# A two-layer attention kernel: products cut in halves, ten evictions moved to VectorE, the first shift in the bias, new job tables

**Profiler page.** The page is one execution under the profiler, slowest core; times in us unless marked ns, Lnnn a source line. Parts: engine busy times, 40 slices in busy tenths (PEclk is TensorE's granted clock), DMA queues, the critical chain, the costliest instruction groups (busy, mean ns, idle before and its releaser), DMA issues.

```text
span 822.0 us, 17919 instructions
## 1 busy us (share of the span) xinstructions
PE 749.1 (91%) x6751; PEld 244.5 (30%) x6751; DVE 550.6 (67%) x1186; ACT 760.8 (93%) x856; POOL 64.0 (8%) x84
## 2 busy tenths in 40 slices
PE   8888889999999899998999999999998789999997
PEld 6222222332322223232332223232232222323332
DVE  7887886667784587666685766846877376377322
ACT  3999899999999999999999999999988799899996
POOL 4111100000020100101011010101001000000000
PEclk9999999999999999999999999999999999999999
DMA  3817336302535025430265114460253402402500
GB/s 105 182 41 178 76 95 177 95 2 77 143 74 134 14 78 142 115 93 22 109 137 140 33 53 133 94 162 9 96 129 88 119 2 106 102 1 79 142 14 14
DMA packets 45933, 73.99 MB, mean 90 GB/s; under 512 B 7344, under 2 KB 23344, under 8 KB 45712
## 3 DMA queue, kind: packets, MB, share of 16 engines
q1 hardware_dynamic: 44032, 67.21, 32.0%
q0 software_dynamic: 1744, 5.44, 2.1%
q10 hardware_dynamic: 64, 0.10, 0.0%
HBM read 36.84 MB, written 35.65 MB: 88 GB/s over the span
## 4 chain that ended last, share of the span: by engine, by line
PE 56%; ACT 22%; DVE 11%; issue 8%; DMA 1%; SPq 1%; DVEq 0%; POOL 0%; ACTq 0%
PE ps_pv L1004 23%; ACT probs L823 21%; PE ps_s L985 13%; PE ps_misc L848 7%; PE ps_misc L844 7%; PE ps_misc L849 5%; PE ps_misc L837 2%; DVE pv_sb L1535 1%; ACT ff_out L775 1%; SPq L510 0%; DVE stat L1078 0%; DMA thirds_dram<-qk_thirds 0%; DMA k_ab<-thirds_dram 0%; DVE xn L1116 0%; DVE qk_thirds L1289 0%
## 5 line engine op out<-in xcount | busy, mean ns | idle before, releaser
L823 ACT ACTIVATE probs<-ps_s 128x1024 f32<-128x1024 f32 x768 | 724.5, 1055 | 29.2 <-PE ps_s L985 28.3
L1004 PE MATMUL ps_pv<-probs,v_aug 128*32 128x512 f32 x3072 | 409.8, 605 | 9.0 <-ACT probs L823 4.5
L985 PE MATMUL ps_s<-q_ab,k_ab 32*128 32x512 bf16 x896 | 88.6, 385 | 27.9 <-ACT probs L823 24.6
L985 PE MATMUL ps_s<-q_c,k_c 32*128 32x512 f32 (+1 forms) x640 | 80.9, 494 | 21.5 <-ACT probs L823 20.1
L1004 PEld LDWEIGHTS ps_pv<-probs,v_aug 128*32 128x32 f32 x3072 | 61.3, 108 | 100.5 <-issue 76.7
L848 PE MATMUL ps_misc<-h_hi,k_w 128*128 128x512 f32 x192 | 87.8, 457 | 0.4 <-DVE tmp L1299 0.3
L1239 DVE CAST h_hi<-ff_out 128x512 fp32r<-128x512 f32 x64 | 27.3, 427 | 89.2 <-ACT ff_out L775 85.7
L849 PE MATMUL ps_misc<-h_lo,k_w 128*128 128x512 f32 x192 | 75.8, 395 | 0.0
L985 PEld LDWEIGHTS ps_s<-q_ab,k_ab 32*128 32x128 bf16 x896 | 22.7, 91 | 165.0 <-ACT probs L823 136.3
L1535 DVE STREAM_TRANSPOSE pv_sb<-ps_pv 128x512 f32<-128x512 f32 x48 | 34.4, 717 | 54.0 <-PE ps_pv L1004 52.0
L985 PEld LDWEIGHTS ps_s<-q_c,k_c 32*128 32x128 f32 (+1 forms) x640 | 30.7, 181 | 120.6 <-ACT probs L823 99.1
(11 more groups left out here) (167 smaller groups left out, 595.2 us busy)
## 6 DMA issues: line engine op xcount, KB each, us to landing
parts_dram<-qk_parts SPq DMA_DIRECT2D x38, 256.0 KB, 3.2
parts_dram<-qk_parts SPq DMA_DIRECT2D x16, 512.0 KB, 2.8
q_c<-parts_dram SPq DMA_DIRECT2D x32, 256.0 KB, 5.1
k_c<-parts_dram SPq DMA_DIRECT2D x32, 256.0 KB, 7.2
thirds_dram<-qk_thirds SPq DMA_DIRECT2D x42, 192.0 KB, 2.8
q_ab<-thirds_dram SPq DMA_DIRECT2D x56, 128.0 KB, 3.0
k_ab<-thirds_dram SPq DMA_DIRECT2D x56, 128.0 KB, 3.3
thirds_dram<-qk_thirds SPq DMA_DIRECT2D x28, 128.0 KB, 2.7
```

Source lines behind the costliest of these rows:

```text
L823: nc.scalar.activation(probs[:, U.slot(s), 2 * half:2 * half + 2], ps_s[:, 2 * pair:2 * pair + 2], ACT.Exp, bias=0.0 if U.first else -SCAL ...
L985: ins = nc.tensor.matmul(ps_s[:, bank, :], k[row:row + n, slot, c * P:(c + 1) * P], q[row:row + n, slot, :], start=True, stop=True)
L1004: ins = nc.tensor.matmul(ps_pv[32 * j:32 * j + 32, :], v_aug[:, U.v, c, a:a + 32], probs[:, U.slot(s), j, :], start=c == 0 and not odd, st ...
```

**Starting point.**

| | before |
|---|---|
| median of 3 runs | 824.66 us |
| the profiled execution | 823.92 us, its span 822.0 us |
| TensorE (PE) busy | 749.1 us, 91% |
| ScalarE (ACT) busy | 760.8 us, 93% |
| VectorE (DVE) busy | 550.6 us, 67% |
| granted clock of TensorE | 0.996 |
| chain that ended last | PE 56%, ACT 22%, DVE 11%, issue 8% |

**Task.**

```python
xn = _layernorm(x)
# layer 0: two softmax maps of each head, their difference normalised
a1 = softmax(q1 @ k1.T * 4 ** -0.5) @ v ; a2 = softmax(q2 @ k2.T * 4 ** -0.5) @ v
o = a1 - lam * a2
o = o * rsqrt(mean(o * o) + EPS) * subln_w * (1.0 - LAMBDA_INIT)
x = x + (o @ W_proj + b_proj) + (mx_quantize(xn) @ mx_quantize(weight).T + bias)
xn = _layernorm(x)
# layer 1: rotated q and k
a = softmax(rot(q) @ rot(k).T * 8 ** -0.5) @ v
h = relu(s0 * (concat([xn, -xn]) @ pm(k0))) * 2
h = relu(s1 * (h @ pm(k1))) * 2
x = x + a @ w_proj + s2 * (h @ pm(k2))     # pm: True -> 1, False -> -1
```

**Patch.** Projections, value products and output products may be split into two jobs of two tiles each (`HALVES`, names with `_a`): the first half frees no bank and nobody takes it. Ten ReLU banks (`DIRECT`) are taken by VectorE straight from PSUM, in two instructions, in place of ScalarE. The exponentials of the first two units have the constant shift as their bias as all others do; the shift rows of `q_c` are cleared by DMAs that need only `shifts` zeroed, and in the branch that data with large norms take, VectorE adds the shift. The first operands are made in another order (q, k, q), and TensorE's 16 transposes that do no work ahead of the first step are gone. In steps 2 and 10 of a unit TensorE's jobs stand ahead of the product with the values, not behind it. All tables are new; of them the loop's, for sequences 2 to 5, is shown.

```diff
-WARM_AGAIN = 16
...
-             project0="dve", project1="dve", ff0="act", ff1="act", ff1_b="act", ff2="act", ff2_b="act", ff_t="dve",
+             project0="dve", project1="dve", ff0="act", ff1_b="act", ff2_b="act", ff_t="dve",
-PE_ONLY = ("ff1", "ff2")
+HALVES = ("q0_a", "k0_a", "v0_a", "q1_a", "k1_a", "v1_a", "quant_mm_a", "project0_a", "project1_a")
+PE_ONLY = ("ff1", "ff2", *HALVES)
+DIRECT = (("ff0", 1, 0), ("ff0", 2, 0), ("ff0", 3, 0), ("ff0", 4, 0), ("ff0", 5, 0), ("ff0", 6, 1), ("ff1_b", 0, 2), ("ff1_b", 6, 3), ("ff1_b", 7, 1), ("ff1_b", 7, 3))
-            ("fast", 0, "q", 0), ("fast", 0, "q", 1), ("fast", 0, "k", 0), ("q0", 0), ("k0", 0), ("exact0", 0)]
-FAST = (("q", 0), ("q", 1), ("k", 0), ("k", 1))
+            ("fast", 0, "q", 0), ("fast", 0, "k", 0), ("fast", 0, "q", 1), ("q0", 0), ("k0", 0), ("exact0", 0)]
+FAST = (("q", 0), ("k", 0), ("q", 1), ("k", 1))
-OWN_BANK = {("fast", 0, "q", 0): 4, ("fast", 0, "q", 1): 2, ("fast", 0, "k", 0): 5, ("q0", 0): None}
+OWN_BANK = {("fast", 0, "q", 0): 4, ("fast", 0, "k", 0): 2, ("fast", 0, "q", 1): 5, ("q0", 0): None}
...
 LOOP = [
-    {0: [("ff0", -1, 0)], 1: [("take", -2, "C", 1), ("ff0", -1, 1)], 2: [("q1", -1)], 4: [("rope", -1, "q", 0)],
-     5: [("rope", -1, "q", 1), ("regroup", -2, "C", 1), ("k1", -1), ("out_t1", -2), ("rope", -1, "k", 0)],
-     7: [("rope", -1, "k", 1), ("ff0", -1, 2)], 8: [("take", 0, "A", 0), ("v1", -1)], 10: [("qk_norm1", -1)],
-     11: [("regroup", 0, "A", 0), ("ff0", -1, 3)], 12: [("project1", -2)], 13: [("exact1", -1), ("ff1", -1, 0, 0),
-     ("ff1", -1, 0, 1), ("ff1", -1, 0, 2), ("ff1_b", -1, 0)], 14: [("ff1", -1, 1, 0), ("norm0", 1, 0), ("ff1", -1, 1, 1),
-     ("norm0", 1, 1)], 15: [("norm0", 1, 2), ("ff1", -1, 1, 2), ("ff1_b", -1, 1)]},
-    {0: [("ff1", -1, 2, 0), ("ff1", -1, 2, 1), ("norm0", 1, 3), ("take", 0, "A", 1)], 1: [("norm0", 1, 4), ("ff1", -1, 2, 2),
-     ("ff1_b", -1, 2)], 2: [("regroup", 0, "A", 1), ("x_t0", 1)], 4: [("quant", 1, 0), ("q0", 1)], 5: [("quant", 1, 1),
-     ("quant", 1, 2), ("quant", 1, 3)], 6: [("ff1", -1, 3, 0), ("ff1", -1, 3, 1), ("quant", 1, 4)], 7: [("ff1", -1, 3, 2),
-     ("ff1_b", -1, 3)], 9: [("take", 0, "B", 0), ("k0", 1), ("quant", 1, 5)], 11: [("quant", 1, 6)], 12: [("bias", 1)],
-     13: [("quant_mm", 1)], 14: [("exact0", 1)], 15: [("regroup", 0, "B", 0), ("ff2", -1, 0)]},
-    {0: [("take", 0, "B", 1)], 1: [("ff2", -1, 1)], 2: [("regroup", 0, "B", 1), ("ff2", -1, 2)], 3: [("ff2_b", -1),
-     ("combine", 0, 0)], 4: [("v0", 1), ("combine", 0, 1), ("combine", 0, 2)], 5: [("combine", 0, 3), ("combine", 0, 4)],
-     7: [("ff_t", -1), ("combine", 0, 5), ("out_t0", 0)], 9: [("take", -1, "C", 0), ("project0", 0), ("regroup", -1, "C", 0)],
-     10: [("norm1", 0, 0)], 11: [("norm1", 0, 1), ("norm1", 0, 2)], 13: [("norm1", 0, 3), ("norm1", 0, 4)],
-     14: [("x_t1", 0)]},
+    {0: [("ff0", -1, 0), ("take", -2, "C", 1)], 1: [("ff0", -1, 1)], 2: [("q1_a", -1), ("q1", -1)],
+     3: [("regroup", -2, "C", 1)], 4: [("k1_a", -1), ("rope", -1, "q", 0), ("out_t1", -2), ("rope", -1, "q", 1)],
+     5: [("k1", -1)], 7: [("rope", -1, "k", 0), ("rope", -1, "k", 1), ("ff0", -1, 2)], 8: [("take", 0, "A", 0), ("v1_a", -1)],
+     9: [("v1", -1), ("regroup", 0, "A", 0)], 10: [("qk_norm1", -1)], 11: [("ff0", -1, 3)], 12: [("project1_a", -2),
+     ("project1", -2), ("norm0", 1, 0), ("norm0", 1, 1)], 13: [("ff1", -1, 0, 0), ("ff1", -1, 0, 1), ("ff1", -1, 0, 2),
+     ("ff1_b", -1, 0), ("norm0", 1, 2)], 14: [("exact1", -1), ("ff1", -1, 1, 0)], 15: [("ff1", -1, 1, 1), ("ff1", -1, 1, 2),
+     ("ff1_b", -1, 1)]},
+    {0: [("norm0", 1, 3), ("ff1", -1, 2, 0), ("ff1", -1, 2, 1), ("take", 0, "A", 1), ("norm0", 1, 4)], 1: [("ff1", -1, 2, 2),
+     ("ff1_b", -1, 2)], 2: [("x_t0", 1)], 3: [("regroup", 0, "A", 1)], 4: [("quant", 1, 0), ("q0_a", 1), ("q0", 1)],
+     5: [("quant", 1, 1)], 6: [("ff1", -1, 3, 0), ("quant", 1, 2)], 7: [("ff1", -1, 3, 1), ("quant", 1, 3), ("ff1", -1, 3, 2),
+     ("ff1_b", -1, 3)], 8: [("quant", 1, 4), ("k0_a", 1)], 9: [("take", 0, "B", 0), ("k0", 1)], 10: [("quant", 1, 5),
+     ("quant", 1, 6)], 12: [("bias", 1)], 13: [("quant_mm_a", 1), ("quant_mm", 1)], 14: [("exact0", 1)],
+     15: [("ff2", -1, 0)]},
+    {0: [("regroup", 0, "B", 0), ("take", 0, "B", 1), ("regroup", 0, "B", 1)], 1: [("combine", 0, 0), ("ff2", -1, 1)],
+     2: [("combine", 0, 1), ("combine", 0, 2)], 3: [("ff2", -1, 2), ("ff2_b", -1)], 4: [("combine", 0, 3), ("v0_a", 1)],
+     5: [("combine", 0, 4), ("v0", 1)], 7: [("combine", 0, 5), ("ff_t", -1)], 8: [("out_t0", 0), ("take", -1, "C", 0)],
+     9: [("project0_a", 0), ("project0", 0)], 10: [("norm1", 0, 0)], 12: [("norm1", 0, 1), ("norm1", 0, 2)],
+     13: [("norm1", 0, 3), ("norm1", 0, 4)], 14: [("x_t1", 0)], 15: [("regroup", -1, "C", 0)]},
 ]
...
+def taker(item):
+    return "dve" if item in DIRECT else TAKER[item[0]]
-    return item[0] in TAKER and item[0] not in PE_ONLY
+    return item[0] in TAKER
+def on_pe(item):
+    return item[0] in TAKER or item[0] in PE_ONLY
-            if item[0] in TAKER or item[0] in ("exact0", "exact1"):
+            if on_pe(item) or item[0] in ("exact0", "exact1"):
-                e = TAKER[item[0]]
+                e = taker(item)
+def tiles_of(item):
+    name, *args = item
+    if name in HALVES:
+        return range(T // 2)
+    return range(T // 2 if (name + "_a", *args) in PLAN.before else 0, T)
...
-        def load_shift(eng, U):
+        def clear_shift(eng, U, first):
-            eng.wait_ge(shift_ops[0], SHIFT_OPS[0])
-            own_instruction(eng)
-            h0 = H if U.kind == "B" else 0
-                eng.dma_start(q_c[ROWS[0] + i::TILE_ROWS, slot:slot + n].bitcast(F32),
-                              shifts[h0:h0 + H, i, :].bitcast(F32)).then_inc(shift_loaded[U.stack], 16)
+                eng.dma_start(q_c[ROWS[0] + i::TILE_ROWS, slot + first:slot + n].bitcast(F32),
+                              shifts[0:TILES * (n - first), i, :].bitcast(F32)).then_inc(shift_cleared[U.stack], 16)
+        def spread_shift(eng, kind):
+            h0 = H if kind == "B" else 0
+            for i in range(PARTS):
+                eng.dma_start(beside[kind][ROWS[0] + i::TILE_ROWS].bitcast(F32),
+                              shifts[h0:h0 + H, i, :].bitcast(F32)).then_inc(shift_spread, 16)
-            wait_taken(sp, ("fast", 0, "q", 1))
-            load_shift(sp, unit("A", 0))
+            sp.wait_ge(ones_made, 2)
+            own_instruction(sp)
+            clear_shift(sp, unit("A", 0), 2)
+            clear_shift(sp, unit("B", 0), 0)
+            sp.wait_ge(shift_ops[0], SHIFT_OPS[0])
+            own_instruction(sp)
+            spread_shift(sp, "A")
+            spread_shift(sp, "B")
+            sp.wait_ge(shift_added, SHIFT_ADDED)
-            load_shift(sp, unit("B", 0))
...
-                                             bias=0.0 if U.first else -SCALE[U.layer] * BOUND[U.layer], scale=SCALE[U.layer]).then_inc(exps_made, 1)
+                                             bias=-SCALE[U.layer] * BOUND[U.layer], scale=SCALE[U.layer]).then_inc(exps_made, 1)
+                tiles = tiles_of(item)
+                tokens = slice(tiles[0] * P, (tiles[-1] + 1) * P)
+                name = name.removesuffix("_a")
-                    ins = in_columns(ps, w, xn_t[:])
+                    ins = in_columns(ps[:, tokens], w, xn_t[:, tokens])
-                    for t in range(T):
+                    for t in tiles:
-                    for t in range(T):
+                    for t in tiles:
...
                     if u == 0:
 
                         if s == 0:
-                            warm(WARM_AGAIN)
                             wait_taken(pe, ("fast", 0, "k", 0))
-                            pe.wait_ge(shift_loaded["A0"], SHIFTED)
+                        elif s == 1:
+                            wait_taken(pe, ("fast", 0, "q", 1))
                         elif s == 4:
                             wait_taken(pe, ("fast", 0, "k", 1))
                         elif s == 8:
                             pe.wait_ge(qk_loaded["A0"], loaded(U))
                             pe.wait_ge(first_k_loaded, 16 * TILES)
                             pe.wait_ge(k_ones_loaded, K_ONES)
+                            pe.wait_ge(shift_cleared["A0"], SHIFTED)
                     elif s == 0:
                         pe.wait_ge(qk_loaded[U.stack], loaded(U))
                         if U.first:
-                            pe.wait_ge(shift_loaded[U.stack], SHIFTED)
+                            pe.wait_ge(shift_cleared[U.stack], SHIFTED)
                     scores(U, s)
                     items = TABLE[u].get(s, [])
                     exact = items and items[0][0] in ("exact0", "exact1")
                     holds = heads_within(int(items[0][0][-1]), items[0][1]) if exact else None
+                    ahead = s % 8 == 2 and not exact
+                    if ahead:
+                        run(items)
                     if s >= 2:
```

(80 more changed lines are left out.)

**After the run.** The edit hardly moved the run time (-0.29%).

| | before | after |
|---|---|---|
| median (20 runs each) | 824.6 us | 822.8 us |
| range | 822.8 to 826.4 us | 820.0 to 823.6 us |
| ratio, 95% interval | | 0.9971 (0.9963 to 0.9978) |
| profiled execution, its span | 823.92, 822.0 us | 820.82, 819.0 us |
| TensorE / ScalarE / VectorE busy | 749.1 / 760.8 / 550.6 us | 746.7 / 755.1 / 554.8 us |

The kernel is 1.8 us faster, where 9 us were forecast. The last two rows, worked out from the starts of the exponentials in the two traces, say where to look: the exponentials begin 2.65 us earlier and then take as long as before, although ScalarE has ten ReLUs fewer among them.

The account below looks back on a forecast made before the run. ScalarE's 768 exponentials (724.5 us) were taken to bound the kernel, with TensorE not far behind. From 824.7 us: start -2.0, evictions -5.2, waits -3, longer bank hold +1, giving 815.5 us, between 809 and 821.

Parts of the forecast that it names:

- the jobs ahead of the values: TensorE's jobs fill its waits for VectorE; with halved products, about 3 us back of ScalarE's 38 us of waits.
- The earlier start: Before the first exponential: the load of the shifts is gone, some 2.5 us come free, counted as 2.0 us.
- The forecast's fear that the operands of step 8 would come late: At the start: the remaining first operands, on the same DMA chain, may be late, so 2.0 us counted, not 2.5.
- The ReLUs moved from ScalarE to VectorE: Ten of 64 ReLUs leave ScalarE at 626 ns each: at most 6.3 us, near 5.2 us because neighbours overlap.
- The longer hold of a bank that VectorE reads twice: At the ten banks: the next job gets the bank some 0.8 us later, mostly free; a loss of 1 us.
- The halved products: Shorter blocks between two steps' scores; with jobs ahead of values, about 3 us of ScalarE's waits back.
- The forecast's way to a slower kernel: VectorE late to the ten banks, halves and jobs ahead of needed scores: waits up 12 us, 829 us; slower 0.07.

**Why the prediction was wrong.**

The forecast was 815.5 us with a range of 809 to 821; the kernel took 822.8. The side was right, the size of the gain was a fifth of the forecast.

**The main cause: the jobs ahead of the values.** In steps 2 and 10 of a unit the change puts TensorE's jobs ahead of the product with the values. The forecast booked that order as a gain: with the halved products it was to give back 3 of the 38 us that ScalarE waits for TensorE. That step failed. The order costs 6.2 us: the same kernel with the values first in all steps took 816.6 us. In the traces ScalarE's waits for scores and for the last product of a bank came to 38.1 us before, 43.2 us after, and 38.9 us with the values first. TensorE works in order. In the steps concerned the values were ready while the job still waited for its single bank, held by a ReLU on ScalarE or a copy on VectorE. Ahead of them, the job's wait stops everything behind it; behind them, the values' 1.06 us run during the wait. In the loop alone (the middle 12 of the 24 units), at full clock, it is 5.0 us of 390. The wait of the values for VectorE's transposition of their bank, which the order was thought to fill, was not even reduced, here before and then after:

```profile
PE ps_pv L1004 <- DVE pv_sb L1535: 3.3, 7, 1.6
...
PE ps_pv L1045 <- DVE pv_sb L1612: 3.4, 4, 1.6
```

Of the Trainium skill, "PSUM — Partial Sum Buffer", section "Engine vs sequencer instructions", says that matmuls start and complete in program order; by that rule, the trace agrees: no matmul of the values began while the job ahead of them stood waiting (0.36 us before the job in step 2 of unit A, 0.79 us in step 10).

**The earlier start** was to bring 2.0 us, and with the job tables of before it brought nothing. The first exponential did begin 2.65 us earlier in the kernel after, limited by ScalarE's roundings, as forecast. But the value product behind the first scores waited 1.5 us for VectorE to free the bank of the last projection, which lengthened the first step by 1.15 us, a wait that the forecast had not counted. In the trace of the kernel before with the new start alone, TensorE's granted clock then fell to half for 6.8 us, which cost 2.3 us more. That kernel took 824.5 us beside 824.4 for the kernel before; with idle transposes in the gap it took 822.9. In the profiled execution of the kernel after the clock stayed up there, so that some 1.4 us of the 2.65 were left after the fourth step. The forecast's fear that the operands of step 8 would come late was unfounded: that step took 1.82 us before and after.

**The ReLUs moved from ScalarE to VectorE** were to bring 5.2 us, ten times 0.52, and this term was mis-sized. A ReLU costs ScalarE 0.47 us between exponentials, and that is worth having only where ScalarE is the limit. With the ten put back on ScalarE and all else as in the kernel after, the kernel took 823.9 us: they bring 1.1 us by the medians, 2.6 us by the ratios to before, and in the loop 0.36 us each. The price of a ReLU is below its duration of 0.60 us because of overlap: an exponential that follows at once begins before the last one has ended, 1.03 us long in the median but 0.905 us apart. "ScalarE: Activation LUTs" of the Trainium skill, section "What ACT_TABLE_LOAD costs", gives about 93 ns for the overlap of activations back to back; here it is 0.13 us.

**The longer hold of a bank that VectorE reads twice** was booked as a loss of 1 us, the right mechanism with too small a size. With the tables of before it cost more than the ten ReLUs brought: the kernel before with the ten banks taken by VectorE and nothing else took 826.1 us, and a single bank, left full while VectorE did its list, held the exponentials for 4.1 us.

**The halved products** were part of the 3 us, and they paid more than was booked: with whole products, each at the place of its second half, the kernel with the values first took 821.3 instead of 816.6 us, 1.9 us of that in the loop.

**From before to after in three differences:** the kernel with the new tables, the new start and the ten banks, but whole products and the values first, is 2.9 us below before (821.3 against 824.1; 4.0 us by the ratio), the halves take another 4.7 us off, and the order puts 6.2 us on. That the three come near the measured -1.8 us proves nothing, as each kernel differs from the next by one of them. So the right side of the forecast was in part luck: the largest gain, of the halves, was booked only as a share of 3 us, and it and the rest outweigh a loss that was booked as a gain. The forecast's way to a slower kernel did name jobs ahead of the scores that ScalarE needs, with 12 us more of waits; the waits grew by 5.1 us, but the likely case gave them no share, and any slower kernel had 7%. What the tables bring by themselves, apart from the start and the banks, was not run.

**What to carry to other kernels.**

On an engine that works in order, what is ready goes first: put a job that needs another engine's release behind work that needs none, and look for the releaser of each wait before calling a new order a filler. Try long jobs that share a bank in halves. When two engines are both over 90% busy, as here, count a moved instruction at its full price only in steps where its old engine was the last to arrive; read that from step lengths, not from busy sums. An engine that takes over an eviction must be free at that point of its own list, not only on average.

**What the runs showed of the hardware.**

In the kernel before with the new start alone, a gap of 1.54 us in front of a value product, at 17.8 us of the span, was followed by 6.8 us of TensorE at half clock (granted clock 0.50), in which the eight matmuls of a step with the values took 1.94 us in place of 1.06. A wait of 2.58 us in the kernel before with ten banks by VectorE was followed by a fall as well. The same gap at the start was followed by 3.4 us at half clock in the kernel with whole products and the values first, and by none in the profiled executions of three others, the kernel after among them. The executions of the kernel after fall into two groups: 820.0 to 821.6 us at a mean clock of 0.995 to 0.999, and 822.3 to 823.6 us at 0.992 to 0.995. The medians of the groups are 2.1 us apart, more than the whole gain of the change. At a mean clock of 0.997 the kernel before took 823.1 to 824.7 us and the kernel after 820.5 and 820.8, a gain of some 3 us. That the gap at the start makes low mean clocks more frequent was tested only on the old tables: none of 11 executions had one above 0.995 with the gap, 5 of 12 with the gap filled. In the kernel after 5 of 20 had.
